# Experts' second product with W2 held, and rows added in memory instead of gathered

### Which function is being tuned?

```python
logits = xf @ gate_w + gate_b
topk_p, topk_i = top_k(softmax(logits), 2)
topk_pn = topk_p / sum(topk_p)
# each expert takes its first C = 320 tokens (idx, padded; tok_w = topk_pn or 0)
h   = relu(xin @ w1[e] + b1[e])            # 320 x 256 -> 320 x 1024
out = (h @ w2[e] + b2[e]) * tok_w          # 320 x 1024 -> 320 x 256
final = zeros(S + 1, d).at[idx].add(out)   # back to token rows
x = x + final[:S]
```

### What was edited?

The second product holds W2 and streams the 320 slots, so the result stands transposed; it gets its bias per partition, is turned back to slots on TensorE during the next expert's first product, and ScalarE scales each row by its weight while copying it. Each slot row in memory carries, beside its 256 numbers, its token's number, the largest router outputs and their experts, from which VectorE and ScalarE work out the weights of an expert's slots. The scaled rows are added by GpSimd's indirect DMA into `sum_dram`, to which the token rows were written before; empty slots add into spare rows behind them. After the last expert `xres` is loaded again from `sum_dram`. Gathers, the weighted additions on VectorE and `experts_dram` are gone; loops over experts are written out.

```diff
+        TOK, VAL, IDX = D, D + 1, D + 9
+        ROW, ROW_KEPT = D + 12, D + 20
+        slots_dram = nc.dram_tensor("slots_dram", (SLOTS, ROW), F32).ap()
+
+        sum_dram = nc.dram_tensor("sum_dram", (T + SLOTS, D), F32).ap()
...
+            for b in range(NB):
+                sp.wait_ge(x1_ready, b + 1)
+                sp.dma_start(sum_dram[b * P:(b + 1) * P, :], xres[:, b, :]).then_inc(x1_out, 16)
...
+                    sp.wait_ge(choice_ready, 2 * e + 2)
                     load_slots(e + 2, j)
-                store_rows(e, j)
...
+            for j in range(2):
+                sp.wait_ge(summed[j], 16 * MT * (E // 2))
+            sums = sum_dram[0:T, :].rearrange("(t p) d -> p t d", p=P)
+            for g in range(NG):
+                sp.dma_start(xres[:, g * G:(g + 1) * G, :], sums[:, g * G:(g + 1) * G, :]).then_inc(x_in[g], 16)
...
+            by_part = slots_dram.rearrange("(p r) d -> p r d", p=P)
+            pool.dma_start(by_part[:, :, 0:D],
+                           zero_row[:, :].unsqueeze(1).to_broadcast([P, SLOTS // P, D])).then_inc(slots_zeroed, 16)
+            pool.dma_start(by_part[:, :, D:ROW], slot_rest[:, :, :]).then_inc(slots_zeroed, 16)
+            pool.dma_start(sum_dram[T:T + SLOTS, :].rearrange("(p r) d -> p r d", p=P),
                            zero_row[:, :].unsqueeze(1).to_broadcast([P, SLOTS // P, D])).then_inc(slots_zeroed, 16)
...
-            with pool.Fori(0, E) as e:
+            def add_rows(e):
+
+                j = e % 2
+                if e >= 1:
+                    pool.wait_ge(summed[1 - j], 16 * MT * ((e + 1) // 2))
+                else:
+                    pool.wait_ge(x1_out, 16 * NB)
+                for m in range(MT):
+                    n = P if m < MT - 1 else MTAIL
+                    pool.wait_ge(row_ready, MT * e + (m + 1))
+                    pool.indirect_dma_start(
+                        out=sum_dram[:, :],
+                        out_offset=bass.IndirectOffsetOnAxis(ap=token[0:n, j, m:m + 1], axis=0),
+                        in_=y_sb[0:n, j, m, :], in_offset=None,
+                        bounds_check=T + SLOTS - 1, oob_is_err=True,
+                        compute_op=ALU.add).then_inc(summed[j], 16)
+
+            for e in range(E):
                 split_w2(e)
-
-
-            pool.wait_ge(gath_zeroed, 1)
-            for j in range(2):
-                pool.wait_ge(y_out[j], 32 * (E // 2))
-
-            def gather(b):
-                if b >= 4:
-                    pool.wait_ge(x2_ready, b - 3)
-                for k in range(TOP_K):
-                    pool.indirect_dma_start(
-                        out=gath[:, b % 4, k, :], out_offset=None, in_=experts_dram[:, :],
-                        in_offset=bass.IndirectOffsetOnAxis(ap=dest[:, b, k:k + 1], axis=0),
-                        bounds_check=SLOTS - 1, oob_is_err=False).then_inc(gathered[b % 4], 16)
-
-            for b in range(3):
-                gather(b)
+                if e >= 1:
+                    add_rows(e - 1)
+            add_rows(E - 1)
...
+            def choice_exps(e):
+                act.wait_ge(choice_ready, 2 * e + 2)
+                nc.scalar.activation(choice[:, 1, :], choice[:, 0, :], ACT.Exp).then_inc(choice_exp, 1)
+
+            def rows_out(e, m):
+                if m == 0:
+                    act.wait_ge(y_turned, e + 1)
+                    act.wait_ge(share_ready, e + 1)
+                    if e >= 2:
+                        act.wait_ge(summed[e % 2], 16 * MT * (e // 2))
+                n = P if m < MT - 1 else MTAIL
+                at = m % 2 * D
+                nc.scalar.mul(y_sb[0:n, e % 2, m, :], bank[4 + m // 2][0:n, at:at + D],
+                              share[0:n, e % 2, m:m + 1]).then_inc(row_ready, 1)
...
                     if f == 1:
                         w2_first(e, 1)
+                    if f >= FC - MT and e >= 1:
+                        rows_out(e - 1, f - (FC - MT))
...
                     slots_hi(e + 1)
+                    choice_exps(e + 1)
                     w1_first(e + 1)
...
             copy_vT(0)
             copy_vT(1)
 
+            for m in range(MT):
+                rows_out(E - 1, m)
+
             for j in range(2):
-                act.wait_ge(y_out[j], 32 * (E // 2))
+                act.wait_ge(summed[j], 16 * MT * (E // 2))
...
+            def choices(e, j):
+
+                dve.wait_ge(xin_in[j], 16 * e - 16 * j + 32)
+                if e >= 2:
+                    dve.wait_ge(summed[j], 16 * MT * (e // 2))
+                vec.tensor_tensor(choice[:, 0, :], xin[:, j, :, VAL + 1], xin[:, j, :, VAL], ALU.subtract).then_inc(choice_ready, 1)
+                vec.tensor_copy(token[:, j, :], xin[:, j, :, TOK].bitcast(U32)).then_inc(choice_ready, 1)
+                step(vec.tensor_scalar(choice[:, 2, :], xin[:, j, :, IDX].bitcast(U32), float(e), None, ALU.is_equal))
+
+            def shares(e, j):
+                dve.wait_ge(choice_exp, e + 1)
+                settle()
+                step(vec.tensor_tensor(choice[:, 2, :], choice[:, 2, :], choice[:, 1, :], ALU.max))
+                link(vec.tensor_scalar(choice[:, 3, :], choice[:, 1, :], 1.0, None, ALU.add))
+                link(vec.reciprocal(choice[:, 3, :], choice[:, 3, :]))
+                vec.tensor_tensor(share[:, j, :], choice[:, 2, :], choice[:, 3, :], ALU.mult).then_inc(share_ready, 1)
...
+            def result(e, c):
+                dve.wait_ge(y_done, DC * e + (c + 1))
+                if e >= 1:
+                    dve.wait_ge(y_turned, e)
+                at = B2 + DC * e + c
+                vec.tensor_scalar(yT_sb[:, c, :], bank[6 + c][:, 0:CAP], cols[:, at:at + 1], None, ALU.add).then_inc(yT_ready, 1)
...
+                    slots_lo(e + 1, (e + 1) % 2)
+                    choices(e + 1, (e + 1) % 2)
                     w1_second(e + 1, 0)
-                if not first:
-                    dve.wait_ge(y_out[j], 16 * e - 16 * j)
-                result(e, j, 0)
-                if follows:
                     w1_second(e + 1, 1)
-                result(e, j, 1)
-                result(e, j, 2)
-
-            dve.wait_ge(b2_in, 16)
+                    shares(e + 1, (e + 1) % 2)
+                for c in range(DC):
+                    result(e, c)
...
-            def add_expert(b, k):
-
-                if k == 0:
-                    dve.wait_ge(gathered[b % 4], 32 * (b // 4 + 1))
-                else:
-                    need("x2 half")
-                ins = vec.scalar_tensor_tensor(out=xres[:, b, :], in0=gath[:, b % 4, k, :], scalar=wtop[:, b, k:k + 1],
-                                               in1=xres[:, b, :], op0=ALU.mult, op1=ALU.add)
-                if k == 0:
-                    mark("x2 half", ins)
-                else:
-                    ins.then_inc(x2_ready, 1)
...
                         pe.wait_ge(xT_lo_ready, DC * e - DC + (c + 1))
+                        if c == 0 and e >= 2:
+                            pe.wait_ge(row_ready, MT * (e - 1))
...
+                    if f == 3 and e >= 1:
+                        turn_rows(e - 1)
+
+            def results(e):
+
+                if e == 0:
+                    pe.wait_ge(rank_read, NB // 2)
+                else:
+                    pe.wait_ge(yT_ready, DC * e)
+                for f in range(FC):
+                    pe.wait_ge(h_lo_ready, FC * e + (f + 1))
+                    pe.wait_ge(w2_lo_ready, 2 * e + (f // H2 + 1))
+                    for c in range(DC):
+                        dst, cs = bank[6 + c][:, 0:CAP], slice(c * P, (c + 1) * P)
+                        mm(dst, w2_hi[:, f, cs], h_hi[:, f, :], start=(f == 0), stop=False)
+                        mm(dst, w2_lo[:, f, cs], h_hi[:, f, :], start=False, stop=False)
+                        ins = mm(dst, w2_hi[:, f, cs], h_lo[:, f, :], start=False, stop=(f == FC - 1))
+                        if f == FC - 1:
+                            ins.then_inc(y_done, 1)
+
+            def turn_rows(e):
+
+                pe.wait_ge(yT_ready, DC * e + DC)
+                pe.wait_ge(xT_lo_ready, DC * min(e + 1, E - 1) + DC)
+                if e >= 1:
+                    pe.wait_ge(row_ready, MT * e)
                 for m in range(MT):
                     n = P if m < MT - 1 else MTAIL
-                    if first and m < 2:
-                        pe.wait_ge(rank_read, NB // 2)
-                    else:
-                        pe.wait_ge(y_ready, MT * e + m - 1)
-                    dst, ms = bank[6 + (MT * j + m) % 2][0:n, 0:D], slice(m * P, m * P + n)
-                    for f in range(FC):
-                        if m == 0:
-                            pe.wait_ge(h_lo_ready, FC * e + (f + 1))
-                            pe.wait_ge(w2_lo_ready, 2 * e + (f // H2 + 1))
-                        mm(dst, h_hi[:, f, ms], w2_hi[:, f, :], start=(f == 0), stop=False)
-                        mm(dst, h_hi[:, f, ms], w2_lo[:, f, :], start=False, stop=False)
```

(172 more changed lines are left out.)

34 lines of the change are left out of this document (6 added, 28 removed).

### What did one profiled run look like?

One profiled execution on the slowest core, in us unless ns is written; L12 is line 12 of the kernel. 1 busy time (PEld: TensorE's weight loads), 2 busy tenths in 40 slices (PEclk: granted clock), 3 DMA queues, 4 the chain that ended last, 5 costly groups with the idle time before them and its releaser, 6 DMA issues.

```text
span 486.3 us, 8938 instructions
## 1 busy us (share of the span) xinstructions
PE 436.2 (90%) x2665; PEld 354.5 (73%) x2665; DVE 363.8 (75%) x1152; ACT 276.7 (57%) x685; POOL 222.9 (46%) x209
## 2 busy tenths in 40 slices
PE   1993999999999799999999999939998889989995
PEld 1431677777766479999999999817786678879773
DVE  5626388999975427777977887436999789989975
ACT  1544888888723035554745564215677477597680
POOL 4302033677884511430441244068887456746620
PEclk9997799999955559999999999979999999999998
DMA  9995000011100042554546260022110000000004
GB/s 261 236 396 183 1 1 1 23 46 54 43 22 21 15 140 90 189 178 135 181 149 218 86 228 29 16 77 79 41 29 7 1 0 3 1 0 0 0 26 148
DMA packets 34431, 40.79 MB, mean 84 GB/s; under 512 B 7630, under 2 KB 30182, under 8 KB 34264
## 3 DMA queue, kind: packets, MB, share of 16 engines
q1 hardware_dynamic: 29064, 32.41, 20.7%
q0 software_dynamic: 3728, 7.86, 4.9%
q10 hardware_dynamic: 1600, 0.05, 0.2%
HBM read 31.93 MB, written 11.53 MB: 89 GB/s over the span
## 4 chain that ended last, share of the span: by engine, by line
PE 59%; DVE 12%; issue 10%; POOL 9%; ACT 6%; DMA 2%; DVEq 0%; SPq 0%; POOLq 0%; ACTq 0%
PE bank L1500 7%; POOL gath L502 6%; PE bank L1746 5%; PE bank L1747 5%; PE bank L1748 5%; PE bank L1729 4%; PE bank L1590 4%; PE bank L1730 4%; PE bank L1731 4%; PE bank L1605 4%; PE bank L1532 3%; PE bank L1663 3%; PE bank L1666 3%; PE bank L1578 2%; POOL rstd L519 2%
## 5 line engine op out<-in xcount | busy, mean ns | idle before, releaser
L487 POOL TENSOR_TENSOR w_lo<-w_raw,w_hi 128x1024 fp32r<-128x1024 f32 x16 | 38.9, 2447 | 96.2 <-ACT w_hi L729 96.2
L1746 PE MATMUL bank<-w_hi,h_hi 128*128 128x256 f32 (+1 forms) x192 | 55.2, 287 | 0.1
L1748 PE MATMUL bank<-w_hi,h_lo 128*128 128x256 f32 (+1 forms) x192 | 53.9, 281 | 0.0
L1747 PE MATMUL bank<-w_lo,h_hi 128*128 128x256 f32 (+1 forms) x192 | 53.8, 280 | 0.0
L1246 DVE CAST h_hi<-h_ring 128x320 fp32r<-128x320 f32 x48 | 44.1, 930 | 11.4 <-ACT h_ring L737 11.4
L456 POOL TENSOR_TENSOR small<-small,mhalf 128x8 f32<-128x8 f32 x16 | 26.7, 1668 | 41.7 <-DVE small L1031 41.5
L737 ACT ACTIVATE h_ring<-bank,b_cur 128x320 f32<-128x320 f32 x64 | 32.3, 527 | 22.8 <-DVE h_lo L1240 14.7
L1605 PEld LDWEIGHTS bank<-v_aug,scratch 128*128 128x128 f32 x256 | 33.2, 191 | 16.4 <-issue 11.0
L502 POOL DMA_INDIRECT gath<-experts_dram,dest x32 | 34.0, 1062 | 22.4 <-DMA experts_dram<-y_sb 14.4
L1729 PE MATMUL bank<-xT_hi,w_hi 128*128 128x320 f32 x128 | 40.9, 320 | 1.1 <-DVE xT_lo L1228 1.1
L513 POOL TENSOR_TENSOR hg_lo<-xnT,hg_hi 128x512 fp32r<-128x512 f32 x24 | 31.0, 1296 | 23.5 <-ACT hg_hi L768 23.5
(11 more groups left out here) (218 smaller groups left out, 1305.6 us busy)
## 6 DMA issues: line engine op xcount, KB each, us to landing
w_raw<-in_L_ffn_w SPq DMA_DIRECT2D x16, 1024.0 KB, 5.4
slots_dram<-zero_row POOLq DMA_DIRECT2D x1, 2560.0 KB, 16.2
xres<-in_x SPq DMA_DIRECT2D x4, 512.0 KB, 7.6
ctx_tok<-in_ctx SPq DMA_DIRECT2D x4, 512.0 KB, 8.5
xin<-slots_dram SPq DMA_DIRECT2D x8, 256.0 KB, 5.0
experts_dram<-y_sb SPq DMA_DIRECT2D x8, 256.0 KB, 3.0
wraw<-in_L_ffn_qweights SPq DMA_DIRECT2D x6, 256.0 KB, 12.5
out_x<-o_sb SPq DMA_DIRECT2D x3, 512.0 KB, 2.9
```

Source lines behind the costliest of these rows:

```text
L487: pool.tensor_tensor(w2_lo[:, half, :], w2_raw[:, half, :], w2_hi[:, half, :].bitcast(F32), ALU.subtract).then_inc(w2_lo_ready, 1)
L1746: mm(dst, h_hi[:, f, ms], w2_hi[:, f, :], start=(f == 0), stop=False)
L1747: mm(dst, h_hi[:, f, ms], w2_lo[:, f, :], start=False, stop=False)
L1748: ins = mm(dst, h_lo[:, f, ms], w2_hi[:, f, :], start=False, stop=(f == FC - 1))
```

### How long did it take before?

| | before |
|---|---|
| median of three (lowest to highest), us | 485.0 (484.14 to 487.65) |
| the profiled execution: span, us | 486.3 |
| TensorE matmuls busy | 436.2 us (90%) |
| VectorE busy | 363.8 us (75%) |
| ScalarE busy | 276.7 us (57%) |
| GpSimd busy | 222.9 us (46%) |
| shares of the chain that ended last | TensorE 59%, VectorE 12%, issue 10%, GpSimd 9%, ScalarE 6%, DMA 2% |

### Faster or slower?

New time over old: 1.059, so slower.

The kernel became slower: 515.0 us (median of four, 513.7 to 518.8) against 486.3 us (median of four) for the kernel before on the same chip. The ratio is 1.059, with a 95% interval of 1.052 to 1.067.

A forecast was written before the change was run, and what follows sets the result against it. TensorE was taken to set the pace from the first expert to the second attention, with order deciding the change. Sum: 485 - 3 + 20 + 2 - 5 + 5 = 504 us, range 491 to 519.

The forecast's parts named there:

- The second product saves 1.5 us an expert, six turns cost 1.16: On TensorE in the experts: second product 8.6 to about 7.1 us, less six turns; about 3 us gained over eight experts.
- The turned slots wait about 3.4 us for the scaled rows, 20 us in six experts: From the second expert, TensorE's turns wait for ScalarE to scale the third row tile in shared banks: 20 us lost.
- The chain behind the landed sums ends nearly as late and adds 2 us: In the experts, next routing numbers wait until rows are added in memory, then W1 casts follow: 2 us added.
- It would end faster, at 476 us, if ScalarE finished the rows before the turns need them: Faster case: rows finished before the turns and attention down to TensorE's bare work; about 476 us, faster by over 1%: 0.10.
- The attention gives back 5 us without its gathers: Second attention: 34 us of GpSimd gathers vanish, but TensorE and VectorE are nearly full there; 5 us gained.
- Storing, gathering and reloading in another way costs 5 us more behind the experts: After the last expert: scaling after two value copies, three indirect DMAs and a 7.6 us reload; about 5 us more.
- the gain put at 3 us: In the eight experts: the shorter second product less the six extra turns, about 3 us gained.
- the loss put at 22: In the experts: 20 us of TensorE waiting for scaled rows, plus 2 us for the chain behind the landed sums.

### Why was the prediction right in direction and range, and where its steps missed?

The main cause of the measured 28.7 us is a pair of waits in the experts that both come from adding weighted rows in memory, and that end together. One is TensorE's: it turns the next expert's slots into two banks that still hold the turned result rows, and must wait until ScalarE has scaled the third row tile. The other is VectorE's and ScalarE's: the next expert's routing numbers may only overwrite their two buffers when the added rows have landed. Each alone held an expert at 20.4 to 21 us, where 16.8 had been enough before. With the first taken away (rows scaled early, the sums kept at their old moment) the kernel took 514.9 us, with the second taken away (four buffers) 513.2 us, with both 487.4 us: the 27.5 us between that and the 515.0 us of the change are shown to come from the two together. Rows scaled early with two buffers, and the sums free to start early, were not run; in the trace of the kernel with both waits gone the third addition landed 5 us after the routing numbers that two buffers would have made wait for it, so by this estimate the second wait would have stayed.

The eight experts took 158.7 us with both waits and 129.5 with neither. Of these 29.2 us, 16.1 are idle time of TensorE, and 13.1 are as many matmuls that took longer (busy 140.9 us against 127.8), with a granted clock of 0.91 over the stretch instead of 0.98.

- *The second product saves 1.5 us an expert, six turns cost 1.16.* Right in kind, but sized too small: the six turns took 0.82 us, and where nothing waited an expert fell from 16.8 to 15.9 us and all eight from 138.5 to 129.5. These 9 us, where about 3 were forecast, are real, but hidden under the waits.
- *The turned slots wait about 3.4 us for the scaled rows, 20 us in six experts.* The mechanism is in the trace: 2.34 us of rest in the expert shown, 14.2 us in six. The rest was mis-sized, and what followed it was not foreseen: the granted clock falls behind it (0.81 over the second product, which took 8.9 us where the full clock would give 7.0). Together that is about 4 us an expert.
- *The chain behind the landed sums ends nearly as late and adds 2 us.* This is the step that failed as an explanation. It is no addend: it is a second hold of the full length. It has three additions of 2.34, 1.56 and 1.43 us with 0.3 us between, 3.2 us from the start of the last to its landing, the exponential, 1.98 us of casts and 2.36 of low parts. With the first wait gone, it kept the kernel at 514.9 us. And W1 behind the routing numbers was not its core: with W1 put ahead the kernel took 511.7 us, and with rows early as well 516.5 us, because relus and results stand in sequence behind the same wait, and in that last run the additions were held behind those relus. The Trainium skill, "PSUM — Partial Sum Buffer", Engine vs sequencer instructions, says that the queues of ScalarE, VectorE and GpSimd are strictly first in, first out; the trace of that run agrees, as VectorE stood 8.16 us at the routing numbers with that next work behind them.
- *It would end faster, at 476 us, if ScalarE finished the rows before the turns need them.* Done that way, with the sums where they were, nothing was gained (514.9 us), as the other hold took over; with that gone as well the kernel took 487.4 us.
- *The attention gives back 5 us without its gathers.* From first to last statistics it took 60.4 us instead of 63.9: 3.5 us.
- *Storing, gathering and reloading in another way costs 5 us more behind the experts.* The gap grew from 8.6 to 18.4 us: 9.8. The forecast named the two value copies ahead of the last rows, but under-priced them and the additions: with the rows put ahead of the copies VectorE's idle time in the gap fell from 18.4 to 13.1 us, which stayed for turning and scaling the rows, the additions, their landing and the reload.

The sum for the experts came out near what was measured, 19 us forecast and 20.2 measured in the profiles, by luck: the gain put at 3 us was 9, the loss put at 22 was 29.2, and the two errors cancel. The two profiles lie 25.4 us apart, 6.4 more than the 19 forecast for the whole kernel: the gap adds 4.8, the attention 1.5, the experts 1.2 and the part behind the attention 1.8, and the part ahead of the experts was 3.0 shorter. The last two were not explained. With both waits gone the kernel stood level with the one before: the experts are then 9 us shorter and the attention 2.5, but the gap behind the experts is 9 us longer, and the part behind the attention 3.3 us, which no run explained.

### What carries over to other kernels?

When two waits end within a few tenths of a microsecond of each other, taking one away shows nothing: test them in all four combinations before saying that either is innocent. A small table that is read by a DMA in flight should have as many buffers as the DMA needs to land, since one wait of a three-number operation halts all that stands behind it on its engine. And a result that returns through a buffer shared with the next input should be fetched in the first idle time of the engine that fetches it: here ScalarE had idle time after the fourth of the first product's eight parts, and did the work after the last three.

### What did the runs show of the hardware?

TensorE's clock fell after short rests: a rest of 2.34 us, behind 8 us of dense matmuls, was followed by 3.2 us in which matmuls stood 0.267 us apart instead of 0.147 at a granted clock of 0.50, the lower of its two levels of 1.2 and 2.4 GHz. The shortest rest of this kind in the kernel after, 1.81 us, was followed by the same fall (0.81 over the next 8.8 us). The Trainium skill, "TensorE: Matmul & The Clock Gate", Part 1, describes the low level as the default that activity releases; these windows agree (0.81 with the rest, 1.00 without one).

Additions by indirect DMA cost GpSimd 1.56 us for 128 rows where VectorE stood idle, against 1.06 for a gather before, and up to 3.46 us where VectorE was casting and subtracting. The lines are from the kernel with both waits gone, GpSimd and VectorE in the same stretch:

```profile
264.30 1.87 POOL L522 DMA_INDIRECT sum_dram<-y_sb,token  x1 [0.16 <-issue]
...
266.48 3.46 POOL L522 DMA_INDIRECT sum_dram<-y_sb,token  x1 [0.30 <-issue]
...
267.20 1.29 DVE L1291 TENSOR_TENSOR h_lo<-h_ring,h_hi 128x320 fp32r<-128x320 f32 x3
```

The Trainium skill, "SBUF — State Buffer", section SBUF: two separate sides, says that VectorE and GpSimd share one pair of ports as an exclusive lock. The trace of this kernel agrees in that the addition took twice as long there; no run here took VectorE's work away alone.
